# Seven block products instead of eight for the gate and up projections of routed experts

## The edit

For a routed pair, the two contraction blocks (0 and 1 of the 256 channels), the two outputs (gate, up) and two token blocks t0 and t1 form a product of 2x2 by 2x2 blocks. Before, it takes eight block products for each expert; now seven, in Winograd's form of Strassen's scheme. The seven use four sums of input blocks (made once, in two halves of the tokens) and four sums of weight blocks (made for each expert, by GpSimd), which are split into high and low parts too. The up projections of both token blocks and the gate of t1 are now put together from banks: ScalarE copies the first product into a second bank, where TensorE adds to it; it copies the fifth product and an intermediate sum to SBUF, and VectorE adds these to the banks. The multiplication by the routing weights is unchanged in size. The down projections use one pair of banks instead of two. Weight splits now cover 9 blocks of 128 columns for each expert instead of 6. The shared pair keeps eight products. The x3 rows that route and sum are stored in the buffer of the gated heads.

```diff
-        silu_g, weighted, hidden, comb = [], [], [], []
+        at = 2 * TOKENS
+        silu_g, weighted, hidden = [[None, None], [None, None]], [[None, None], [None, None]], [[None, None], [None, None]]
+        for t in range(2):
+            for e in range(2):
+                silu_g[t][e], at = cut(og, at, BT)
+                weighted[t][e], at = cut(og, at, BT)
+                hidden[t][e], at = cut(og, at, BT)
...
+        x_sums = [nc.alloc_sbuf_tensor_at("row_sums_first", [P, 8 * BT], F32R, offset=og_base),
+                  nc.alloc_sbuf_tensor_at("row_sums_second", [P, 8 * BT], F32R, offset=work_base)]
+        sum_raw = [tab_q[:, i * BT:(i + 1) * BT] for i in range(3)] + [work[:, 8 * BT:9 * BT]]
+
+        def sum_at(part, half, i):
+            return x_sums[half][:, (4 * part + i) * BT:(4 * part + i + 1) * BT]
+
+
+        ops_hi = [wbuf[0][:, 0:OPS_COLS], wbuf[1][:, 0:OPS_COLS]]
+        w_sums = tab_k[:, 2 * BT:2 * BT + 2 * 4 * P]
+        ops_lo = [w_edge[:, 0:OPS_COLS], mov[:, CH * BT:CH * BT + OPS_COLS]]
...
-            def expert_up(p, b, n, w, first=False, between=None):
...
+            def shared_up(b, first=False):
...
+            def half_pair(p, half, w, downs, first=False, between=None):
+                t0, t1 = 2 * half, 2 * half + 1
+                n0 = BLOCKS * p + t0
+                done = 4 * (p - 1) + 2 * half
+                if half == 0:
+                    pe.wait_ge(s_wsplit_hi, 4 * p)
+                    pe.wait_ge(s_wsplit_lo, 3 * p)
+                if isinstance(p, int) and p == 1:
+                    pe.wait_ge(s_xsum_hi, 4 * (half + 1))
+                    pe.wait_ge(s_xsum_lo, 4 * (half + 1))
+
+                def product(dst, e, slot, x, start=False):
+                    cols = slice(e * OPS_E + slot * P, e * OPS_E + (slot + 1) * P)
+                    wh, wl = ops_hi[w][:, cols], ops_lo[w][:, cols]
+                    pe.matmul(dst[:, 0:BT], wl, x[0], start=start, stop=True, skip_group_check=True)
+                    pe.matmul(dst[:, 0:BT], wh, x[0], start=False, stop=True, skip_group_check=True)
+                    return pe.matmul(dst[:, 0:BT], wh, x[1], start=False, stop=True, skip_group_check=True)
+
+                x00, x01, x11 = [[xn_at(part, k, b) for part in range(2)] for k, b in ((0, t0), (1, t0), (1, t1))]
+                x_sum = [[sum_at(part, half, i) for part in range(2)] for i in range(4)]
+
+                for e in range(2):
+                    if not first:
+                        pe.wait_ge(s_silu_done, 2 * n0 - 3 + e)
+                    elif e == 0:
+                        pe.wait_ge(s_silu_done, 2 * n0 - 1)
+                    else:
+                        pe.wait_ge(s_hidden_done, 2 * n0 - 1)
+                    product(bank[e], e, G0, x00, start=True).then_inc(s_first, 1)
+                for e in range(2):
+                    if first:
+                        pe.wait_ge(s_added, BLOCKS - 1)
+                    else:
+                        pe.wait_ge(s_up_first, done - 1 + e)
+                    product(bank[4 + e], e, SUMS, x_sum[0], start=True).then_inc(s_fifth, 1)
+                for e in range(2):
+                    pe.wait_ge(s_first_kept, done + e + 1)
+                    product(bank[2 + e], e, SUMS + 1, x_sum[1]).then_inc(s_sum2, 1)
+                for e in range(2):
+                    product(bank[e], e, G1, x01).then_inc(s_g_ready, 1)
+                for e in range(2):
+                    pe.wait_ge(s_sum2_kept, done + e + 1)
+                    product(bank[2 + e], e, SUMS + 2, x_sum[2]).then_inc(s_sum3, 1)
+                for e in range(2):
+                    pe.wait_ge(s_fifth_kept, done + e + 1)
+                    product(bank[4 + e], e, U1, x_sum[3]).then_inc(s_cross, 1)
+                if between is not None:
+                    between()
+                else:
+                    downs[0]()
+                for e in range(2):
+                    pe.wait_ge(s_up_second, done + e + 1)
+                    product(bank[2 + e], e, SUMS + 3, x11).then_inc(s_g_ready, 1)
+                downs[-1]()
+
+            def pair_products(p, w, first=False):
+                def down(q, b, v):
+                    return lambda: expert_down(q, b, v)
+
+                if first:
+                    def rows_of_weights():
+                        turn_comb(1)
+
+                    def shared_last():
+                        pe.wait_ge(s_comb_kept, 2)
+                        shared_down(BLOCKS - 1)
+
+                    half_pair(p, 0, w, [shared_last], first=True, between=rows_of_weights)
+                else:
+                    half_pair(p, 0, w, [down(p - 1, 2, 1 - w), down(p - 1, 3, 1 - w)])
+                half_pair(p, 1, w, [down(p, 0, w), down(p, 1, w)])
 
 
...
+            def hidden_unit(n, t, e, up):
+                dve.wait_ge(s_weighted_done, 2 * (n - BLOCKS) + e + 1)
+                dve.wait_ge(s_hid_lo, 2 * n - 3 + e)
+                dve.tensor_tensor(hidden[t][e], up[e], weighted[t][e], ALU.mult).then_inc(s_hidden_done, 1)
+
+            def low_parts(n, t):
+                for e in range(2):
+                    dve.wait_ge(s_hid_hi, 2 * n + e + 1)
+                    dve.tensor_tensor(hid_at(t, e, 1), hidden[t][e], hid_at(t, e, 0).bitcast(F32),
+                                      ALU.subtract).then_inc(s_hid_lo, 1)
+
+            def second_ups(done, n):
+                for e in range(2):
+                    dve.wait_ge(s_sum3, done + e + 1)
+                    dve.wait_ge(s_fifth_kept, done + e + 1)
+                    dve.wait_ge(s_hidden_done, 2 * n - 1 + e)
+                    dve.tensor_tensor(up_second[e], bank[2 + e][:, 0:BT], fifth[e],
+                                      ALU.add).then_inc(s_up_second, 1)
+
+            def first_up(done, e):
+                dve.wait_ge(s_cross, done + e + 1)
+                dve.wait_ge(s_sum2_kept, done + e + 1)
+                dve.tensor_tensor(up_first[e], bank[4 + e][:, 0:BT], up_first[e], ALU.add).then_inc(s_up_first, 1)
...
+            def half_pair(p, half, w, first=False, last=False):
+                n0 = BLOCKS * p + 2 * half
+                done = 4 * (p - 1) + 2 * half
+                if isinstance(p, int) and p == 1 and half == 1:
+                    add_down(BLOCKS - 1, BLOCKS - 1, again=False)
+                elif not first:
+                    add_down((2 * half - 3) % BLOCKS, n0 - 3)
+                second_ups(done, n0)
+                if first:
+                    sums_low(1)
+                else:
+                    low_parts(n0 - 1, 1)
+                for e in range(2):
+                    first_up(done, e)
+                    hidden_unit(n0, 0, e, up_first)
+                if not first:
+                    add_down((2 * half - 2) % BLOCKS, n0 - 2)
+                if half == 1 and not last:
+                    split_ups(p, w)
+                low_parts(n0, 0)
+                for e in range(2):
+                    hidden_unit(n0 + 1, 1, e, up_second)
...
+            def half_pair(p, half, w, first=False, last=False):
+                n0 = BLOCKS * p + 2 * half
+                done = 4 * (p - 1) + 2 * half
+                second = isinstance(p, int) and p == 1 and half == 1
+                for e in range(2):
+                    act.wait_ge(s_first, done + e + 1)
+                    act.wait_ge(s_silu_done, 2 * n0 if first else 2 * n0 - 1 + e)
+                    act.activation(bank[2 + e][:, 0:BT], bank[e][:, 0:BT], ACT.Copy).then_inc(s_first_kept, 1)
+                for e in range(2):
+                    act.wait_ge(s_fifth, done + e + 1)
                     if not first:
...
+                        act.wait_ge(s_up_second, done - 1 + e)
+                    act.activation(fifth[e], bank[4 + e][:, 0:BT], ACT.Copy).then_inc(s_fifth_kept, 1)
+                for e in range(2):
+                    act.wait_ge(s_sum2, done + e + 1)
                     if not first:
...
-            silu_gates(0, first=True)
+                        act.wait_ge(s_hidden_done, 2 * n0 - 3 + e)
+                    act.activation(up_first[e], bank[2 + e][:, 0:BT], ACT.Copy).then_inc(s_sum2_kept, 1)
+                for e in range(2):
+                    silu_gate(n0, 0, e, fresh=first)
+                if first:
+                    sums_high(1)
+                else:
+                    if not second:
+                        act.wait_ge(s_y_ready, n0 - 2)
+                    for e in range(2):
+                        high_part(n0 - 1, 1, e, hidden[1])
+                if half == 0:
+                    if not last:
+                        split_gates(p, w)
+                elif not last:
+                    split_others(p, w)
+                act.wait_ge(s_y_ready, n0 - 1 if not first else BLOCKS - 1)
+                high_part(n0, 0, 0, hidden[0])
+                for e in range(2):
+                    silu_gate(n0 + 1, 1, e, fresh=first)
```

(174 more changed lines are left out.)

262 lines of the change are left out of this document (140 added, 122 removed).

## The program it belongs to

```python
g = jax.nn.silu(jnp.einsum('th,eih->tei', h, w_gate))      # e = 32, i = 128, h = 256
u = jnp.einsum('th,eih->tei', h, w_up)
routed = jnp.einsum('tei,ehi->th', g * u * combine[:, :, None], w_down)
sg = jax.nn.silu(h @ sh_gate.T)
shared = sg * (h @ sh_up.T) @ sh_down.T
return (routed + shared).reshape(B, S, Hd)
```

## Where the time went without the edit

| | |
|---|---|
| median of 3 runs | 794.78 us (794.75 to 796.02) |
| profiled execution, its own time | 796.76 us |
| span of the profile | 794.6 us |
| TensorE busy | 766.6 us (96%), 5960 matmuls |
| VectorE busy | 509.1 us (64%) |
| ScalarE busy | 293.5 us (37%) |
| GpSimd busy | 255.5 us (32%) |
| chain that ended last, TensorE's share | 86% |

### Its profile

How to read it: one execution, slowest core, us unless ns; L and a number is a source line. 1 busy time by engine, 2 the same in 40 slices (tenths; PEclk the granted TensorE clock), 3 DMA queues, 4 the chain that set the end, 5 groups by cost and what they waited for, 6 DMA issues and landing times.

```text
span 794.6 us, 16852 instructions
## 1 busy us (share of the span) xinstructions
PE 766.6 (96%) x5960; PEld 749.8 (94%) x5960; DVE 509.1 (64%) x1279; ACT 293.5 (37%) x567; POOL 255.5 (32%) x228
## 2 busy tenths in 40 slices
PE   6878999999999999998999999999999999999998
PEld 6768999999999989988999999999999999999997
DVE  5886777777777762599655555555555655555554
ACT  6562222222222226763433333333333343334332
POOL 5560210220224037633433333333333333333332
PEclk9897999999999999999999999999999999999999
DMA  7300000000003000002233232222333233322222
GB/s 269 129 27 1 28 2 27 26 0 27 0 0 107 2 6 36 1 1 75 66 108 103 61 104 100 100 99 62 100 104 104 66 106 103 100 81 80 61 62 101
DMA packets 25908, 52.37 MB, mean 66 GB/s; under 512 B 3344, under 2 KB 20624, under 8 KB 25872
## 3 DMA queue, kind: packets, MB, share of 16 engines
q1 hardware_dynamic: 25872, 51.90, 20.2%
HBM read 50.08 MB, written 1.81 MB: 65 GB/s over the span
## 4 chain that ended last, share of the span: by engine, by line
PE 86%; DVE 9%; ACT 2%; POOL 1%; issue 1%; DMA 1%; SPq 0%; DVEq 0%; ACTq 0%
PE bank L426 25%; PE bank L427 24%; PE bank L428 24%; PE bank L525 4%; PE bank L553 3%; PE bank L530 3%; PE bank L512 2%; DVE moving_parts L770 1%; DMA gated_heads<-in_w_tok 1%; DVE gated_heads L880 1%; DVE router L991 1%; PE bank L459 1%; POOL xn_lo L1415 1%; PE bank L467 1%; DVE router L1003 0%
## 5 line engine op out<-in xcount | busy, mean ns | idle before, releaser
L1506 POOL TENSOR_TENSOR gated_heads<-gated_heads 128x392 f32<-128x392 f32 x128 | 132.0, 1032 | 274.5 <-ACT gated_heads L1327 272.4
L1088 DVE TENSOR_TENSOR gated_heads<-bank,gated_heads 128x392 f32<-128x392 f32 x136 | 76.7, 567 | 165.1 <-POOL gated_heads L1506 144.5
L426 PE MATMUL bank<-xn_hi,weights_even 128*128 128x392 f32 x416 | 146.2, 351 | 6.2 <-DVE gated_heads L1088 2.6
L427 PE MATMUL bank<-xn_hi,weights_even 128*128 128x392 f32 x416 | 142.3, 342 | 0.0
L428 PE MATMUL bank<-xn_lo,weights_even 128*128 128x392 f32 x416 | 141.4, 340 | 0.0
L426 PE MATMUL bank<-xn_hi,weights_odd 128*128 128x392 f32 x384 | 134.3, 350 | 0.7 <-DVE gated_heads L1088 0.7
L427 PE MATMUL bank<-xn_hi,weights_odd 128*128 128x392 f32 x384 | 130.9, 341 | 0.0
L428 PE MATMUL bank<-xn_lo,weights_odd 128*128 128x392 f32 x384 | 130.2, 339 | 0.0
L1327 ACT ACTIVATE gated_heads<-bank 128x392 f32<-128x392 f32 x136 | 67.4, 499 | 165.9 <-PE bank L428 165.9
L1332 ACT ACTIVATE moving_parts<-gated_heads 128x392 fp32r<-128x392 f32 x136 | 71.6, 529 | 98.9 <-DVE gated_heads L1088 98.9
L426 PEld LDWEIGHTS bank<-xn_hi,weights_even 128*128 128x128 f32 x416 | 78.5, 189 | 7.9 <-DVE gated_heads L1088 2.9
(11 more groups left out here) (152 smaller groups left out, 1389.1 us busy)
## 6 DMA issues: line engine op xcount, KB each, us to landing
gated_heads<-comb_dram SPq DMA_DIRECT2D x128, 196.0 KB, 3.3
weights_raw<-in_w_ffn SPq DMA_DIRECT2D x17, 768.0 KB, 5.7
weights_raw<-in_w_qkvg SPq DMA_DIRECT2D x8, 512.0 KB, 3.6
gated_heads<-in_patches SPq DMA_DIRECT2D x4, 588.0 KB, 6.1
gated_heads<-in_patches SPq DMA_DIRECT2D x4, 392.0 KB, 4.2
out_ch<-token_store SPq DMA_DIRECT2D x4, 392.0 KB, 2.4
weights_raw<-in_w_o SPq DMA_DIRECT2D x2, 512.0 KB, 5.8
gated_heads<-in_patches SPq DMA_DIRECT2D x4, 196.0 KB, 3.0
```

The costliest lines, as they stand in the source:

```text
L426: pe.matmul(dst, wl, xh, start=first, stop=False)
L427: pe.matmul(dst, wh, xh, start=False, stop=False)
L1088: dve.tensor_tensor(hidden[e], bank[2 * e + 1][:, 0:BT], silu_g[e] if shared else weighted[e], ALU.mult).then_inc(s_hidden_done, 1)
L1506: pool.tensor_tensor(weighted[e], silu_g[e], comb[b % 2][:, e * BT:(e + 1) * BT], ALU.mult).then_inc(s_weighted_done, 1)
```

## Expected

TensorE alone was taken to bound the routed experts, with the other engines' added work fitting beside it. 794.8 - 34.4 (matmuls removed) + 1.5 (next pair's weights) + 3 (start) = 765 us, range 759 to 779.

## Measured

Slower: a run takes 13.3% more time than it did.

The kernel with the change takes 901.08 us (median of 4 runs, 900.28 to 903.57) beside 795.4 us for the kernel before: a ratio of 1.1326, 95% interval 1.1304 to 1.1349. It is slower by 106 us where 765 us was predicted.

What follows compares the result with a forecast made beforehand.

Steps and rivals of the forecast that it cites:

- What bounds the kernel, and the removed work: In the routed experts TensorE alone sets the time; 192 matmuls fewer, 34.4 us, all on the path.
- The copies and sums come ahead of TensorE's need: In two-block steps, product copies and intermediate sum come 0.5 us or more early, VectorE's last-product sum about 3 us.
- the next pair's weights: VectorE's split of the up blocks ends near TensorE's need: 0 to 0.5 us a pair, 1.5 us likely in all.
- VectorE needs 9.3 us of 11.8: Per two-block step, VectorE's 16 operations at about 0.56 us and half a split take 9.3 us, fitting in 11.8.
- The clock: TensorE's granted clock was read as 1.00 over 355 us of the routed experts; the sum has no term for it.
- The rival: ScalarE, VectorE and GpSimd queues wait in a ring: two-block steps last 13.3 us, adding 48, 808 us; slower: chance 0.06.
- The start of the routed experts, 3 us: There GpSimd does another weight split and four sums before it can weigh, delaying the first steps: 3 us once.

## Looking back

### Why the prediction was wrong

**The main cause.** The change leaves one pair of accumulator banks for the down projections instead of two, and puts the addition that empties it behind six other operations in VectorE's in-order queue. So TensorE stops once in each two-block step, in front of the second down projection: 3.8 us and 2.1 us in the two steps of a pair, 79 us from 440 to 880 us, where the kernel before has no wait in its steady pairs. With that addition alone moved ahead of four of the six, and nothing left out, the kernel took 814.2 us instead of 901.1, its waits there were 0.35 and 0.25 us, and the clock was 1.00. The 14 pairs between the first and the last routed one took 83 us more than before, and 4 us less with the addition moved: the whole 87 us lie there. A second cause, some 20 us at the two ends of the routed experts, stayed in both kernels and is what keeps the kernel with the addition moved slower than the one before.

**What bounds the kernel, and the removed work: right.** TensorE alone set the time, and 192 matmuls went away at about 0.18 us each. The saving of some 34 us in TensorE's work is real, and lost in the waits.

**"The copies and sums come ahead of TensorE's need": incomplete, and this is the step that failed.** The prediction went through the queues in program order and, but for 1.5 us for the next pair's weights, put nothing in its sum for waits in a step. It followed the copies of the first and fifth product, the intermediate sum and the sum for the last product. They do come in time: no wait for them shows from 440 to 880 us. It did not follow the wait for the banks of the down projection, although the change says that there is one pair now. Between the two down projections TensorE has about 1.1 us of work, and VectorE had to get through the rest of six operations and the addition (1.03 us) in it. With nearly all of GpSimd's columns left out, and so VectorE's low parts at about their old duration, each step still waited 1.0 us and took 13.05 us, where one of before takes 12.85, and the kernel took 823.0 us. In the steady pairs this omission alone turns the gain of 2.2 us a pair into a loss of 0.4.

**"VectorE needs 9.3 us of 11.8": mis-sized.** The price of about 0.56 us for each operation is right for the kernel before, where a low part took 562 ns. Beside GpSimd's new work it takes 1376 ns; VectorE is busy for 12.0 us of a step (192 of 255 us, in steps of 15.98). With GpSimd's weight sums and splits cut to 4 columns, low parts took 928 ns and the kernel 841.0 us, with the multiplication cut too 602 ns and 823.0 us; so it is GpSimd's work that stretches it. The Trainium skill, "SBUF — State Buffer", section "Who interferes with whom", says that a VectorE instruction with two SBUF inputs contends with a GpSimd instruction that reads SBUF, through a shared read interface. The rows agree: the low part has two SBUF inputs and stretches, the addition has one and stays at 555 ns. Its further rule, that a GpSimd instruction that only writes doesn't contend, is borne out at two places, where low parts ended before a GpSimd fill beside them did; once the pair took 1.57 us beside a fill of 0.94 us, as it did without one.

**The queue and GpSimd's blocking act through one wait, so their worth doesn't add.** Moving the addition ahead of four operations gives back 87 us; cutting GpSimd's sums, splits and multiplication 78 us; the moved addition and the cut sums and splits together 85 us. The stretched low parts stand in front of the addition in either order. With the four operations gone from between, they end early enough: VectorE is idle for 0.54 us before the addition, waiting for TensorE, and cutting the sums changed nothing (816.0 us in one run beside 814.2).

**The clock: not in the sum.** Within some 1.5 us of the end of each wait of 3.8 us from 475 to 735 us, and of three of the eight waits of 2.1 us between them, TensorE's granted clock goes to 0.50 for about 3 us, and matmuls start every 0.33 us instead of 0.18. A pair of the changed kernel takes 31.95 us: 23.5 of matmuls at full clock (132 at 0.178), 5.9 of waits, and 2.5 that are left for slow matmuls and restarts. That this rest is mostly the clock is an estimate (a mean granted clock of 0.93 over 255 us makes 2.2 us a pair) and was not isolated.

**The rival ("the in-order queues of ScalarE, VectorE and GpSimd wait on each other, a step lasts 13.3 us, and the time is 808 us"): the right kind, but mis-sized and given 0.06.** The step took 16.0 us, and what counted was TensorE's wait for banks that VectorE empties, not a ring of the three.

**The start of the routed experts, 3 us: mis-sized, and the end put at nothing.** In the kernel with the addition moved, where the steady pairs take 25.51 us (25.7 before), TensorE's first routed product comes 4.6 us later than before (380.57 against 376.00 us). The first pair takes 35.2 us, 9.5 more than a pair of before, and the last one, to TensorE's end, 36.6 us where it was 29.2 (the 414.7 us from the first routed product to TensorE's end, less 15 pairs). That is 21.5 us, of which the 14 pairs between, 355.9 us where they were 359.8, give back 3.9: together the 17.6 us between the spans (812.2 and 794.6). In the kernel with the change as it was, the same three places lose 20.4 us (3.2, 12.1 and 5.1). Had every pair between gained its whole 2.2 us, that is 31 us, with these 20 us lost the kernel would have taken about 785 us (an estimate): 765 us was out of reach even without the wait for the banks. TensorE waits there 5.0 us before the first product, 2.2 us for the router's last operation, which VectorE now does later, 3.5 us for ScalarE's copy of the routing weights, and 4.2 us near the end. None of these was tried by itself, so the cause of this part stays open.

**The next pair's weights (VectorE's split of the up blocks), 0 to 0.5 us a pair: about right** in the kernel with the addition moved, where TensorE waits 0.6 us a pair for them.

### What to carry to other kernels

Before a change that removes matmuls is costed by their number, list every bank that it takes away from another use, and find the operation that empties what is left in its engine's in-order queue: here moving one addition ahead of four operations was worth 87 us. Durations of VectorE read where GpSimd had little work hold only there; when GpSimd gets more work, VectorE's operations with two SBUF inputs must be costed longer (here 1376 ns for 562). A gain of 8% in TensorE's work of one stage is soon gone: even with all large waits removed, a pair gained 0.2 of its 2.2 us, because three waits of 0.25 to 0.6 us were left, and the ends of the stage cost more than that. Cost the first and the last pass through a changed loop by themselves: here they lost 20 us, against 3 us forecast.

### What the runs showed of the hardware

- VectorE and GpSimd stretch each other: a VectorE subtraction with both inputs in SBUF took 562 ns alone and 1376 ns on average with GpSimd at work (two of them 3.76 us), GpSimd's multiplication 1032 and 1144 ns. VectorE's additions from a bank took 557 and 555 ns.
- A wait can cost more than its own length: from 603 to 606 us, right after 3.76 us of idleness, TensorE's granted clock was 0.50. After a wait of 2.10 us it was 0.54 from 619.5 to 623.2 us, but after five of the eight such waits from 491 to 720 us it stayed at 1.00. With waits of 1.57 us in every step it was 1.00 from 420 to 800 us.
- A short wait also costs more than the idle time in the record. Three waits a pair of 1.2 us in all went with 25.51 us a pair, about 2.0 above the 132 matmuls at 0.178 us. A matmul's record lasts 0.34 us and the next one starts 0.18 us after its start, so that about 0.16 us of each gap is hidden under the record before it; and the matmul behind a wait is followed by the next after 0.25 us (614.10 and 614.35 us in the kernel with GpSimd's multiplication cut too).
- GpSimd filled 1016 columns with a constant in 944 ns and subtracted 1024 columns in 2481 ns.
